# Second attention: GpSimd's product for row tile 1 issued earlier and with a per-row operand, the output weights' lows on VectorE

## The edit

GpSimd's `p_high` for tile 1 is issued ahead of `minus_max` of tile 3, where it stood behind it. In `p_high` the product with the broadcast inverse (`tensor_tensor`) becomes a `tensor_scalar` whose factor is one number per row, and an empty instruction that raises a semaphore is put ahead of it. `ow_low` goes from GpSimd to VectorE, in the same step (t = 2 of the even heads), after the inverse. The same changes hold for all 16 heads, save that the first head's tile 1 is made outside of `step`.

```diff
@@ GpSimd
 def p_high(h, t):
     pool.wait_ge(sem("b_rden"), 4 * h + t + 1)
     pool.wait_ge(sem(f"b_pt{t}"), 16 * h)
+    pool.nop().then_inc(sem("b_free"), 1)
     for s, (c0, w) in enumerate(SEG):
-        last = pool.tensor_tensor(XS[t][:, 0, c0:c0 + w], X[:, t, c0:c0 + w],
-                                  rden[:, t, s:s + 1].to_broadcast([P, w]), ALU.mult)
+        last = pool.tensor_scalar(XS[t][:, 0, c0:c0 + w], X[:, t, c0:c0 + w],
+                                  rden[:, t, s:s + 1], None, ALU.mult)
     last.then_inc(sem("b_hip"), 1)
-
-def ow_low(g):
-    hi, lo = (OW[:, s, bass.ds(2 * g, 2), :] for s in range(2))
-    pool.wait_ge(sem("o_hi"), g + 1)
-    pool.tensor_tensor(lo, ostage[:], hi, ALU.subtract).then_inc(sem("o_split"), 1)

-def step(h, g=None, last=False):
+def step(h, last=False):
     for t in range(TT):
+        if t == 3 and not last:
+            p_high(h + 1, 1)
         if not last:
             minus_max(h + 1, t)
         if t == 1:
             p_high(h, 3)
-        elif t == 2 and g is not None:
-            ow_low(g)
-        elif t == 3 and not last:
-            p_high(h + 1, 1)
@@ VectorE
+def ow_low(g):
+    hi, lo = (OW[:, s, bass.ds(2 * g, 2), :] for s in range(2))
+    dve.wait_ge(sem("o_hi"), g + 1)
+    dve.tensor_tensor(lo, ostage[:], hi, ALU.subtract).then_inc(sem("o_split"), 1)
@@ VectorE, step, in the loop over t
     if t == 1 and not first:
         o_low(h - 1, 1 - par)
+    if t == 2 and pair is not None:
+        ow_low(pair)
     if t % 2 and not last:
         v_low(h + 1, 1 - par, t // 2)
```

More of the change, by code:

```diff
@@ L1439, in step @@
                                     p_high(h, 3)
-                                elif t == 2 and g is not None:
-                                    ow_low(g)
-                                elif t == 3 and not last:
-                                    p_high(h + 1, 1)
                         def two_heads(g, last=False):
-                            step(2 * g, g)
+                            step(2 * g)
                             step(2 * g + 1, last=last)
@@ L1647, in o_low, with step @@
                                .then_inc(sem("b_olow"), 1)
-                        def step(h, par, first=False, last=False):
+                        def step(h, par, first=False, last=False, pair=None):
                             for t in range(TT):
@@ L1678, in _ @@
                             v_low(0, 0, b)
-                        step(0, 0, first=True)
+                        step(0, 0, first=True, pair=0)
                         step(1, 1)
                         with dve.Fori(1, H // 2 - 1) as g:
-                            step(2 * g, 0)
+                            step(2 * g, 0, pair=g)
                             step(2 * g + 1, 1)
-                        step(H - 2, 0)
+                        step(H - 2, 0, pair=H // 2 - 1)
                         step(H - 1, 1, last=True)
```

## The computation

```python
out_txt = sdpa(q, k_txt, v_txt)          # softmax(q k / sqrt(128)) v over 255 rows
out_img = sdpa(q, k_img, v_img)          # the same over 257 rows
out = (out_txt + out_img).reshape(B, S, INNER)
return out @ o_w + o_b
```

## Baseline

| what | value |
|---|---|
| time, three runs | 645.83, 645.90, 647.14 us, median 645.9 |
| the profiled execution | 650.47 us, its span 648.7 us |
| granted TensorE clock, mean | 0.984 |
| busy share of the span | PE 90%, DVE 68%, ACT 62%, POOL 58% |
| busy, us | PE 586.9, DVE 440.5, ACT 403.2, POOL 374.6 |
| time between two loads of output weights (one pair of heads), starts 399.76 and 420.40 us | 20.64 us |
| VectorE's subtraction of 512 columns for the values (L1640), mean | 680 ns |

### Its profile

The page is one execution under the profiler, slowest core; times in us unless marked ns, Lnnn a source line. Parts: engine busy times, 40 slices in busy tenths (PEclk is TensorE's granted clock), DMA queues, the critical chain, the costliest instruction groups (busy, mean ns, idle before and its releaser), DMA issues. The chain is left out here.

```text
span 648.7 us, 15790 instructions
## 1 busy us (share of the span) xinstructions
PE 586.9 (90%) x5363; PEld 400.4 (62%) x5363; DVE 440.5 (68%) x1100; ACT 403.2 (62%) x979; POOL 374.6 (58%) x484
## 2 busy tenths in 40 slices
PE   4869999989899988999989899999998689999996
PEld 2536656557455547885457688888787435555554
DVE  5676877775699528999748788888887363333332
ACT  2457888774344425889747878888888245555552
POOL 1568888963287758786804333433334237777773
PEclk9789999999999998999999999999999899999999
DMA  8247867754000004333305756556556896000000
GB/s 239 47 98 148 164 160 135 167 92 114 2 1 0 1 2 130 115 114 98 98 18 83 122 111 122 101 113 129 113 113 99 236 332 207 0 0 0 0 0 33
DMA packets 132895, 62.57 MB, mean 96 GB/s; under 512 B 103570, under 2 KB 128916, under 8 KB 132852
## 3 DMA queue, kind: packets, MB, share of 16 engines
q1 hardware_dynamic: 132852, 62.01, 41.6%
HBM read 35.78 MB, written 0.52 MB: 56 GB/s over the span
## 5 line engine op out<-in xcount | busy, mean ns | idle before, releaser
L1557 ACT ACTIVATE l1head_X<-l1head_X,l1head_nm,l_rq 128x257 f32<-128x257 f32 (+1 forms) x128 | 75.4, 590 | 22.7 <-POOL l1head_nm L1431 22.7
L1431 POOL TENSOR_TENSOR l1head_nm<-l1head_mx,l_nrq 128x2 f32<-128x2 f32 x64 | 16.3, 255 | 105.9 <-DVE l1head_mx L1619 85.3
L1802 PE MATMUL bank<-all_xT,moe_WG 128*128 128x512 f16 x336 | 76.9, 379 | 0.4 <-POOL moe_WD L1755 0.3
L1951 DVE TENSOR_TENSOR moe_su<-bank,moe_si 128x512 f32<-128x512 f32 x28 | 19.4, 692 | 69.4 <-ACT moe_si L1865 69.4
L1496 PE MATMUL bank<-l1head_PT,l1head_V 128*128 128x128 f16 x768 | 53.6, 220 | 11.4 <-DMA l1head_PT<-all_ln_x 11.4
L834 DVE CUSTOM_DVE_ANT_0 l0head_X<-bank,l_mask 128x512 f32<-128x512 f32 x64 | 43.9, 687 | 24.0 <-PE bank L578 23.5
L1802 PEld LDWEIGHTS bank<-all_xT,moe_WG 128*128 128x128 f16 x336 | 32.7, 98 | 35.0 <-DVE moe_su L1951 1.2
L1496 PEld LDWEIGHTS bank<-l1head_PT,l1head_V 128*128 128x128 f16 x768 | 45.3, 98 | 13.7 <-DMA l1head_PT<-all_ln_x 13.3
L1482 PE MATMUL bank<-all_wide,l_QS_ 128*128 (+1 forms) x192 | 51.9, 379 | 0.7 <-DVEq L1666 0.7
L1619 DVE CUSTOM_DVE_ANT_0 l1head_X<-bank,l_rK 128x257 f32<-128x257 f32 (+1 forms) x128 | 48.7, 418 | 5.4 <-PE bank L1482 5.4
L1752 POOL TENSOR_TENSOR moe_WG<-all_wide,moe_WG 128x256 f16<-128x256 f32 x56 | 36.5, 673 | 25.4 <-ACT moe_WG L1851 25.4
(11 more groups left out here) (215 smaller groups left out, 1542.4 us busy)
## 6 DMA issues: line engine op xcount, KB each, us to landing
all_scales<-in_ffn_scales SPq DMA_DIRECT2D x8, 384.0 KB, 3.6
all_wide<-in_L_ffn_w_gate SPq DMA_DIRECT2D x8, 352.0 KB, 6.9
all_wide<-in_L_ffn_w_up SPq DMA_DIRECT2D x8, 352.0 KB, 7.0
all_ahead<-in_w_o_rows SPq DMA_DIRECT2D x4, 512.0 KB, 4.2
all_ahead<-in_L_xattn_k_w SPq DMA_DIRECT2D x8, 256.0 KB, 2.9
all_ahead<-in_L_xattn_ki_w SPq DMA_DIRECT2D x8, 256.0 KB, 3.1
all_ahead<-in_L_xattn_v_w SPq DMA_DIRECT2D x8, 256.0 KB, 2.9
all_ahead<-in_L_xattn_q_w SPq DMA_DIRECT2D x8, 256.0 KB, 3.1
```

What stands on the lines that cost most here:

```text
L1557: act.activation(X[:, t, c0:c0 + w], X[:, t, c0:c0 + w], ACT.Exp, bias=nm[:, t, s:s + 1], scale=rq[:, t:t + 1], accum_out=den[:, t, s:s + ...
L1802: last = pe.matmul(out[:], WG[:, u % 4, l, m, k, :], xT[:, r, k, :], start=(n == 0), stop=(n == 5))
```

## Expected

The prediction took TensorE to bound the second attention, with VectorE the next limit. Closing most of TensorE's gap was worth at most 8 x 0.8 = 6.4 us, likely 4 to 5, giving 641.5 us, range 638.8 to 645.8.

## Measured

Change in run time: -0.36%.

The changed kernel takes 645.65 us (median of 20 runs, 642.3 to 650.0), the kernel before 648.39 us (20 runs, 645.83 to 650.22). The ratio is 0.9964, 95% interval [0.9947, 0.9981]: faster by 0.36%, some 2.3 us (the two medians stand 2.7 us apart). The forecast was 4.4 us (645.9 to 641.5).

What follows compares the result with a forecast made beforehand.

Steps and rivals of the forecast that it cites:

- TensorE sets the pace, and its one gap per pair of heads is tile 1's late transpose: Second attention: TensorE works through a pair's 20.6 us except roughly 0.7 us in most pairs, awaiting tile 1's probabilities' transpose.
- GpSimd's product for tile 1 was late only through its place behind tile 3's small product: GpSimd's queue: tile 1's inverse was ready long before; issuing its product earlier removes VectorE's 0.7 to 0.9 us wait per head.
- The gap is worth at most 6.4 us: TensorE's gap in the second attention: closing most of it gains at most 8 x 0.8 = 6.4 us, likely 4 to 5.
- The per-row form shortens a segment from 0.61 to about 0.3 us: GpSimd's product: one streamed operand should cut a segment from 0.61 to about 0.3 us, estimated from a 611 ns cast.
- The new overlap blocks VectorE for 0.3 to 0.6 us a head, less than it saves: Tile 1's product over VectorE's low half of tile 0, every head: costs VectorE 0.3 to 0.6 us, below the wait replaced.
- Moving the output weights' subtraction to VectorE removes 0.74 us of blocking for about 0.65 us of work: Once per pair: 0.74 us of blocking goes; VectorE gains about 0.65 us of work, half within its 0.4 us score wait.
- VectorE is busy for over 9 of a head's 10 us and becomes the next limit: Second attention: VectorE, busy over 9 of a head's 10 us, limits next, so the likely gain is 4 to 5 us.
- The total, 4.4 us: Whole kernel: forecast gain of 4.4 us, from 645.9 to 641.5 us; chance of faster 0.80, same 0.11, slower 0.09.

## Review

### Why the prediction was right on the order and wrong on the form

The main cause of the outcome: the new issue order closes TensorE's gap, and the per-row form takes back more than half of that through tile 3. With the order alone changed (the empty instruction kept) the kernel took 641.68 us against 647.25 for the kernel before on the same chip, ratio 0.9909 [0.9877, 0.9941]. But GpSimd's `tensor_scalar` with a factor per row takes 936 ns for a segment of 257 or 255 columns where the `tensor_tensor` with the broadcast factor takes 616 ns. The two segments of tile 3 take 1.85 us, VectorE waits 0.5 to 0.6 us for them in every head, and its whole chain up to tile 1's transpose is later. With the tensor_tensor form back and the rest of the change kept, the kernel took 641.4 us, ratio 0.9915 [0.9877, 0.9952], against 0.9964 [0.9947, 0.9981] for the change; a pair of heads took 19.86 us against 20.30 for the change and 20.64 before.

- **TensorE sets the pace, and its one gap per pair of heads is tile 1's late transpose.** Right. The gap closes in every kernel in which tile 1 is issued early and tile 3 is not slow; a steady pair then takes 19.86 us with TensorE busy for all of it, 0.78 us under the 20.64 of before.
- **GpSimd's product for tile 1 was late only through its place behind tile 3's small product.** Right. Moved ahead, VectorE's wait of 0.7 to 0.9 us for it is gone. The empty instruction is not what removed it: in the kernel with the old order, the tensor_tensor form, that instruction and the output weights' subtraction on VectorE, the wait still stood at 0.7 to 0.9 us.
- **The gap is worth at most 6.4 us.** The order alone gained 0.91% [0.59, 1.23], 5.6 to 5.9 us, close to this bound, but the bound was partly luck. The 6.4 us were read as eight gaps of 0.8 us. Only five of the eight waits behind them are the gap of a steady pair, 0.51 to 0.62 us each in that row; the two longest, 1.74 and 1.27 us, stand in the first pairs, and with the order alone changed 5.9 us still stood in the same row, in the first and last pairs. The whole difference of a steady pair, 0.78 us, times 8 happens to be 6.2 us.
- **The per-row form shortens a segment from 0.61 to about 0.3 us.** Wrong, and the step that failed. The estimate went from a cast of 512 columns in 611 ns and assumed that one streamed operand is what counts. The segment takes 0.936 us, three times the estimate. With the old order and the output weights as before, the form (and the empty instruction) made the kernel slower: 656.73 us, ratio 1.0161 [1.0117, 1.0205], a pair from 20.64 to 21.72 us.
- **Tile 3 was left out of the sum.** The prediction followed tile 1, where the change moved something, and not tile 3, which uses the same line. With the slow form at tile 1 alone the pair still took 19.86 us (ratio 0.9889 [0.9840, 0.9938]); at tile 3 alone it took 20.42 us (0.9986 [0.9955, 1.0017]). At tile 1 the product has 2.5 us until VectorE wants it; at tile 3 VectorE comes as soon as it is through with two jobs of 0.75 and 0.68 us. Tile 3's product also starts late: it is queued behind tile 1's small product, 1.8 us after its inverse is ready, as tile 1's was behind tile 3's. Whether it could go ahead in its turn, and what the form would then cost, was not run.
- **The new overlap blocks VectorE for 0.3 to 0.6 us a head, less than it saves.** Right that the two engines block each other, but not by that size, and nothing of it reached the time. In the changed kernel VectorE's low half of tile 0 stays at 0.88 us, and GpSimd's product is what gets longer: 2.08 to 2.39 us for two segments that take 1.85 us alone. With the tensor_tensor form back, VectorE takes 1.24 us instead of 0.88, next to a wait of 0.77 us for scores in every second head; with the order alone changed it takes 1.67 or 1.78 us, and TensorE has no gap even so. The Trainium skill, "SBUF — State Buffer", section "SBUF: two separate sides", says that VectorE with two SBUF inputs and a GpSimd instruction that reads SBUF exclude each other from a shared port pair, which the one that starts first holds for its whole instruction; these rows agree, as where the two meet one or both get longer.
- **Moving the output weights' subtraction to VectorE removes 0.74 us of blocking for about 0.65 us of work.** The price was right: 672 ns. With this move and the empty instruction as the only changes the kernel was a little faster, 644.66 us, ratio 0.9954 [0.9931, 0.9976]; once the order is changed it brings nothing that shows (19.86 us a pair with or without it), since TensorE is then the limit. The two gains don't add up.
- **VectorE is busy for over 9 of a head's 10 us and becomes the next limit.** Wrong. It was busy for 17.6 of a pair's 20.64 us, 8.8 of 10.3 a head. With the order alone changed it was busy for 18.7 of 19.86 us and TensorE for all 19.86; TensorE stays the limit, and with the tensor_tensor form back VectorE waits up to 0.8 us at a time for its scores.
- **The total, 4.4 us.** Measured about 2.3 us. With the form as it was, the forecast would have been met or passed: 0.85 to 0.91% are 5.5 to 5.9 us, with intervals of about 0.3 to 0.4% on either side.

Why the per-row form is slow inside GpSimd isn't shown; only its duration is. What the empty instruction does to the time by itself isn't shown either; the kernels at 19.86 us a pair hold it.

### What to carry to other kernels

Price an operation on GpSimd from a row of that same operation and operand kind; if the trace has none, keep the form as it was and change only the order, or give the new form a term of its own that may come out as a loss. When a shared line gets slower or faster, look at every place that runs it and at how long its consumer can wait there: the one with no slack sets the price. Where one late hand-over makes the gap, the first fix that closes it takes all of the gain, and a second adds nothing: here the order alone and the order with the moved subtraction both gave 19.86 us a pair. And ask of a total of waits how many of them lie in the steady part.

### What the runs showed of the hardware

- GpSimd's `tensor_scalar` with one float32 factor per row, float32 in and float16 out, took 936 ns for 257 or 255 columns; `tensor_tensor` with the same factor broadcast took 616 ns, and a cast of 512 columns 611 ns. So one streamed operand alone did not make a form fast: a column took 1.2 ns in the cast, 2.4 ns in the broadcast product and 3.6 ns in the product with a factor per row. The Trainium skill, "GPSIMD Engine Reference", section "Performance versus the Vector engine", gives 4497 ns for a `tensor_tensor` of 2048 float32 columns, 2.2 ns a column; the 1.16 us for 512 columns here (2.3 ns) and the 616 ns for 257 (2.4 ns) come close, and at 3.6 ns a column the per-row form stands apart from it.
- A VectorE instruction with two SBUF inputs and a GpSimd product that meet lengthen one another, and it can be either one: GpSimd's small product of 0.20 us took 0.63 us under VectorE's subtraction of the output weights (0.68 us), and VectorE's two segments of 0.88 us took 1.62 us under GpSimd's subtraction (1.16 us).
